# The second mixture of a four-layer kernel as 30 routed f32 tiles in two lists, in place of eight dense experts

**Trace summary.** The page is one execution under the profiler, slowest core; times in us unless marked ns, Lnnn a source line. Parts: engine busy times, 40 slices in busy tenths (PEclk is TensorE's granted clock), DMA queues, the critical chain, the costliest instruction groups (busy, mean ns, idle before and its releaser), DMA issues.

```text
span 1393.2 us, 23503 instructions
## 1 busy us (share of the span) xinstructions
PE 1301.3 (93%) x7218; PEld 1087.1 (78%) x7218; DVE 986.2 (71%) x2337; ACT 817.6 (59%) x2029; POOL 683.2 (49%) x709
## 2 busy tenths in 40 slices
PE   6999999997899999989999799999999999999894
PEld 3556888885688888778887488888887888888783
DVE  7997556666877777745557577878778787876753
ACT  6964222334666767764222577776787777785363
POOL 1111555542343444434551246666777776765453
PEclk9999999999999999999999999999999999999897
DMA  6224555552201011011110594000321010032283
GB/s 234 83 95 125 167 183 166 166 185 68 85 32 61 32 53 39 1 46 39 49 42 23 164 335 122 1 1 17 84 107 32 31 62 31 32 128 98 95 299 105
DMA packets 73077, 129.42 MB, mean 93 GB/s; under 512 B 7381, under 2 KB 36713, under 8 KB 72460
## 3 DMA queue, kind: packets, MB, share of 16 engines
q1 hardware_dynamic: 67963, 118.66, 26.1%
q0 software_dynamic: 4432, 8.43, 1.9%
q10 hardware_dynamic: 576, 1.05, 0.2%
HBM read 86.75 MB, written 43.32 MB: 93 GB/s over the span
## 4 chain that ended last, share of the span: by engine, by line
PE 73%; DVE 12%; ACT 5%; issue 5%; POOL 3%; DMA 1%; SPq 0%; another core or an unknown queue 0%; POOLq 0%; ACTq 0%; DVEq 0%
PE ps L1448 9%; PE ps L1581 9%; PE ps L1554 9%; PE ps L1532 7%; PE ps L1599 7%; PE ps L1392 6%; PE ps L1564 5%; PE ps L1462 5%; PE ps L1543 3%; PE ps L1408 3%; PE ps L1218 3%; PE ps L1790 2%; POOL urs L955 2%; DVE usum L3063 1%; ACT probs L2237 1%
## 5 line engine op out<-in xcount | busy, mean ns | idle before, releaser
L962 POOL TENSOR_TENSOR probs<-probs,prec 128x512 f32<-128x512 f32 x192 | 202.3, 1054 | 284.8 <-DVE prec L3099 284.7
L2237 ACT ACTIVATE probs<-ps,nmax 128x256 f32<-128x256 f32 x384 | 178.8, 472 | 178.0 <-DVE nmax L3092 119.4
L1554 PE MATMUL ps<-k_feat,q_feat 128*128 128x256 f32 x768 | 198.4, 381 | 2.6 <-ACT q_feat L2227 1.9
L1581 PE MATMUL ps<-probs_t,v_tok 128*128 128x256 f32 x768 | 197.7, 380 | 0.2 <-ACT ob L2256 0.2
L955 POOL TENSOR_TENSOR urs<-uve,neg_half 128x4 f32<-128x4 f32 x136 | 137.0, 1007 | 55.5 <-DVE uve L3064 44.7
L1554 PEld LDWEIGHTS ps<-k_feat,q_feat 128*128 128x128 f32 x768 | 136.8, 190 | 16.8 <-issue 3.5
L1581 PEld LDWEIGHTS ps<-probs_t,v_tok 128*128 128x128 f32 x768 | 130.9, 190 | 10.6 <-ACT probs_t L2246 0.4
L1564 PE MATMUL ps<-ident,probs 128*128 128x128 f32 x768 | 116.3, 274 | 17.2 <-ACT probs_t L2246 16.3
L1564 PEld LDWEIGHTS ps<-ident,probs 128*128 128x128 f32 x768 | 92.1, 140 | 50.2 <-issue 22.4
L2246 ACT ACTIVATE probs_t<-ps 128x512 f32<-128x512 f32 x192 | 115.4, 601 | 0.9 <-PE ps L1564 0.9
L2156 ACT ACTIVATE gated<-ps 128x512 f32<-128x512 f32 x48 | 28.7, 598 | 136.0 <-PE ps L1448 134.0
(11 more groups left out here) (429 smaller groups left out, 3686.4 us busy)
## 6 DMA issues: line engine op xcount, KB each, us to landing
rows_in<-zero_rows SPq DMA_DIRECT2D x3, 5200.0 KB, 35.2
tile_w<-in_l3f_w SPq DMA_DIRECT2D x21, 385.5 KB, 7.1
w<-in_l1f_w SPq DMA_DIRECT2D x24, 256.0 KB, 5.2
spread_w<-we_dram SPq DMA_DIRECT2D x16, 384.0 KB, 3.6
kv_cross<-kv_out SPq DMA_DIRECT2D x20, 256.0 KB
kv_first<-kv_out SPq DMA_DIRECT2D x16, 256.0 KB
spread_w<-we_dram SPq DMA_DIRECT2D x16, 256.0 KB, 4.1
w<-in_l2f_w SPq DMA_DIRECT2D x8, 512.0 KB
```

The source lines that it names most:

```text
L962: pool.tensor_tensor(p3, p3, spread(prec[g % 3][:, :], [P, TB, S]), ALU.mult)\
L1554: mm = pe.matmul(ps[g % 2][:, j * S:(j + 1) * S], q_feat[:, h, j * P:(j + 1) * P], k_feat[:, kv, :], start=True, stop=True)
L1581: mm = pe.matmul(ps[6][:, 0:S], v_tok[:, tb, kv * P:(kv + 1) * P], probs_t[g % 2][:, tb, :], start=tb == 0, stop=tb == TB - 1)
L2237: ins = act_e.activation(probs[g % 4][:, j, :], ps[g % 2][:, j * S:(j + 1) * S], ACT.Exp, bias=nmax[g % 3][:, j:j + 1], **kw, accum_out=ps ...
```

**Starting point.**

| quantity | value |
|---|---|
| median of 3 runs (lowest, highest) | 1389.5 us (1389.11, 1389.65) |
| span of the profiled execution | 1393.2 us, of which PE is busy 1301.3 (93%) |
| last product of L2X ends | 612.1 us |
| first and last product of the dense mixture | 620.4 and 756.1 us |
| first scores of L3X | 788.0 us |

**Task.**

```python
logits32 = einsum('gsd,de->gse', rms_normed(x) * ..., router_logits)
_, choices = jax.lax.approx_max_k(logits32, k=2)            # 2 of 8 experts for each token
sorted_xs = x_flat[xs_indices, :]                           # tokens by expert
gate_out = jax.lax.ragged_dot(sorted_xs, w_gate, ...)       # 256 -> 2 x 256
activation = jax.nn.gelu(gate_out[:, 0, :]) * gate_out[:, 1, :]
expert_outputs = jax.lax.ragged_dot(activation, linear, ...)  # 256 -> 256
out = einsum('blkd,blk->bld', expert_outputs[back] * scale, combine_weights)
```

**Patch.** The dense second mixture is replaced by routed tiles of 128 rows in f32, one product each in place of three. There are two lists: token tiles 0 to 5 make the first 19 tiles, token tiles 6 and 7 the other 11. In each list the first eight tiles belong to experts 0 to 7, whose weights (768 KB each) are loaded during L2X and stay; the 11 and 3 "later" tiles take whatever expert has more rows, with a fresh load of 768 KB each into one of four buffers (`MID_SETS`). The number of tiles does not depend on the data. Per tile PE makes two transposes (`mid_turn`), eight products 128x128 (`mid_gates`) and two 128x256 (`mid_down`); ACT copies, applies gelu and weights the output; DVE multiplies (`mid_prod`); POOL writes the rows to DRAM. Routing of the first six token tiles moves into the last steps of L2X; that of the last two into tiles 4 to 12. POOL puts rows into the lists with 16 indirect transfers (12 before the first tile, one each after the writes of tiles 11 to 14), and SP zeroes the lists during L2X (8 transfers).

Other work moves: the eight `HIGH_SELF` pieces go from L2X to tiles 12 to 20; the layer norm of batches 0 to 2 for L3X goes into tiles 24 to 32, that of batch 3 to steps 0 to 7 of L3X; the load of the self attention's output weights (2 MB) goes to L3X's opening and its split to steps 2 to 10 (ACT in four pieces, POOL in eight). The late context products stay in the opening, one step earlier. The diff, cut to its core (blank lines left out):

```diff
-KV_LATE_AT = ((-6, -4, -3), (-5, -4, -4, -3, -3, -2))
+KV_LATE_AT = ((-6, -4, -3), (-6, -5, -5, -4, -4, -3))
...
+MID_TILES = ((0, 19), (19, 30))
+MID_LATER = (11, 3)
...
+MID_RING = 8
+MID_SETS = 4
...
+                    if j >= MID_RING:
+                        sp.wait_ge(*mid_at("act", j - MID_RING + 1))
+                    sp.dma_start(mid_x[j % MID_RING][:, :], mid_rows[bass.ds(block, 1)].rearrange("n p d -> p (n d)"))\
+                        .then_inc(mid_rows_loaded(j)[0], 16)
...
+                def later(i):
+                    if i >= MID_SETS:
+                        sp.wait_ge(*mid_at("down", mid_tile_of(i - MID_SETS) + 1))
+                    sp.dma_start(mid_more_w[i % MID_SETS][:, :], T["l2f_w"][bass.ds(experts_of[i], 1)].rearrange(
+                        "e p n -> p (e n)")).then_inc(mid_weights_loaded(mid_tile_of(i))[0], 16)
...
+                sp.wait_ge(*mid_at("placed", 16 * CHOICES * 3 * TB))
+                for j in range(MID_RING):
+                    rows(j)
+                experts_of, blocks = registers(0)
+                sp.wait_ge(s["out_ready"], L2X.total)
+                for i in range(MID_SETS):
+                    later(i)
+                store_kv(len(KV_ALL) - KV_GAPS[2], len(KV_ALL) - KV_GAPS[2] + KV_WITH_MID, kv_late)
+                first_b = MID_TILES[1][0]
+                for j in range(MID_RING, first_b):
+                    rows(j)
+                    i = j - MID_RING - 3 + MID_SETS
+                    if MID_SETS <= i < MID_LATER[0]:
+                        later(i)
+                sp.wait_ge(*mid_at("placed", 16 * CHOICES * NT))
+                for j in range(first_b, first_b + MID):
+                    rows(j)
+                more = registers(1)
+                experts_of, blocks = experts_of + more[0], blocks + more[1]
+                for i in range(MID_LATER[0], sum(MID_LATER)):
+                    later(i)
+                for i in range(4):
+                    sp.wait_ge(*mid_put_all(first_b, i))
+                kv_all_stored(len(KV_ALL) - KV_GAPS[2] + KV_WITH_MID)
+                for b in range(3):
+                    load_mid_got(b)
+                for j in range(first_b + MID, MID_ALL):
+                    rows(j)
+                store_kv(len(KV_ALL) - KV_GAPS[2] + KV_WITH_MID, len(KV_ALL) - 3, kv_late)
+                for i in range(4):
+                    sp.wait_ge(*mid_put_all(MID_ALL, i))
+                load_mid_got(3)
...
-            expert_weights(L2F, layer_done, 5)
-            store_kv(len(KV_ALL) - KV_GAPS[2], len(KV_ALL), kv_late)
...
+            mid_fixed_weights()
+            mid_tiles()
+            sp.wait_ge(shift_ready, LAST_LN * B + 3)
+            for n in range(4):
+                sp.dma_start(wsets[1]["o"][:, 4 * n:4 * n + 4, :], T["l3s_o"][:, 4 * n:4 * n + 4, :])\
+                    .then_inc(lw["wo_in"], 16)
+            store_kv(len(KV_ALL) - 3, len(KV_ALL), kv_late)
...
+                if t == 65:
+                    pool.wait_ge(*mid_at("zeroed", 16 * MID_ZERO_AT))
+                    pool.wait_ge(*mid_at("places", 1))
+                if 65 <= t < 69:
+                    mid_scatter(2)
...
+            mid_scatter(4)
...
+            root_mean_square(2)
+            for j in range(MID_ALL):
+                pool.wait_ge(*mid_at("out", j + 1))
+                pool.indirect_dma_start(mid_out[:, :], bass.IndirectOffsetOnAxis(ap=mid_to[:, j:j + 1], axis=0),
+                                        mid_y[j % 4][:, :], None, bounds_check=CHOICES * NTOK - 1,
+                                        oob_is_err=False).then_inc(mid_signal(f"put{j % 4}"), 16)
+                if j == 11:
+                    pool.wait_ge(*mid_at("places", 4))
+                if 11 <= j < 15:
+                    mid_scatter(1)
+                if j in (22, 23, 24):
...
-            experts(L2F)
...
+            def mid_turn(j):
+                pe.wait_ge(*mid_rows_loaded(j))
+                if j >= 2:
+                    pe.wait_ge(*mid_at("copied", j - 1))
+                for kb in range(KB):
+                    mm = pe.transpose(ps[j % 2][:, kb * P:(kb + 1) * P], mid_x[j % MID_RING][:, kb * P:(kb + 1) * P],
+                                      ident[:, :])
+                mm.then_inc(mid_signal("turned"), 1)
+            def mid_gates(j):
+                pe.wait_ge(*mid_at("copied", j + 1))
+                pe.wait_ge(*mid_weights_loaded(j))
+                if j >= 2:
+                    pe.wait_ge(*mid_at("act", j - 1))
+                w = mid_weights(j)[:, 0:MID_GU].rearrange("p (k g f) -> p k g f", k=KB, g=2)
+                for g in range(2):
+                    for fb in range(2):
+                        for kb in range(KB):
+                            at_ = (2 * g + fb) * P
+                            mm = pe.matmul(ps[2 + j % 2][:, at_:at_ + P], w[:, kb, g, fb * P:(fb + 1) * P],
+                                           mid_feat[j % 2][:, kb, :], start=kb == 0, stop=kb == KB - 1)
+                mm.then_inc(mid_signal("gates"), 1)
+            def mid_down(j):
+                pe.wait_ge(*mid_at("act", j + 1))
+                if j >= 2:
+                    pe.wait_ge(*mid_at("out", j - 1))
+                w = mid_weights(j)[:, MID_GU:MID_W].rearrange("p (k d) -> p k d", k=2)
+                for fb in range(2):
+                    mm = pe.matmul(ps[6 + j % 2][:, 0:D], mid_act[:, j % 3, fb * P:(fb + 1) * P], w[:, fb, :],
+                                   start=fb == 0, stop=fb == 1)
+                mm.then_inc(mid_signal("down"), 1)
...
+            mid_turn(0)
+            for j in range(MID_ALL + 2):
+                if j + 1 < MID_ALL:
+                    mid_turn(j + 1)
+                if j < MID_ALL:
+                    mid_gates(j)
+                if j == 2:
+                    pe.wait_ge(at["l2x"]["y_added"], B)
+                if j == 4:
+                    turn_part(SECOND_LN, 3, h_mid, quantised, SECOND_LN * B, ps[4])
+                if j == 6:
+                    mid_logits(2)
+                if j == 10:
+                    mid_ranks(2)
+                if j >= MID_ALL - 1:
+                    b = j - MID_ALL + 1
+                    turn_part(LAST_LN, b, h_late, quantised, (LAST_LN - 1) * B + b + 1, ps[4 + b % 2])
+                if j >= 2:
+                    mid_down(j - 2)
+            pe.wait_ge(*mid_at("out", MID_ALL))
+            keys_values(KV_LATE_FIRST[1], ps[0:2])
...
+            for j in range(MID_ALL + 3):
+                if j < MID_ALL:
+                    mid_copy(j)
+                if 1 <= j <= MID_ALL:
+                    mid_gelu(j - 1)
+                if j >= 3:
+                    mid_weighted(j - 3)
+                if j == 2:
+                    centre_part(SECOND_LN, 3, h_mid)
+                if j == 5:
+                    second_copy(3, ps[4])
+                if j == 10:
+                    mid_exp(2)
+                if 12 <= j < 20:
+                    high_self(j - 12)
+                if MID_ALL - 2 <= j < MID_ALL + 1:
+                    centre_part(LAST_LN, j - MID_ALL + 2, h_late)
+                if MID_ALL + 1 <= j:
+                    copy_late(LAST_LN, j - MID_ALL - 1)
+            copy_late(LAST_LN, 2)
...
-            act_e.activation(w_high["o"][:, :, :], wsets[1]["o"][:, :, :], ACT.Copy).then_inc(lw["wo_hi"], 1)
...
+                if t in (2, 4, 6, 8):
+                    p = (2, 4, 6, 8).index(t)
+                    part = slice(4 * p, 4 * p + 4)
...
+                        act_e.wait_ge(lw["wo_in"], 64)
+                    act_e.activation(w_high["o"][:, part, :], wsets[1]["o"][:, part, :], ACT.Copy)\
+                        .then_inc(lw["wo_hi"], 1)
...
+                if 3 <= t < 11:
+                    i = t - 3
+                    low = low_output(wsets[1]["o"], slice(2 * i, 2 * i + 2), i // 2 + 1)
...
+            def mid_prod(j):
...
+                if j >= 3:
+                    v.wait_ge(*mid_at("down", j - 2))
+                v.tensor_tensor(mid_act[:, j % 3, :], ps[2 + j % 2][:, 2 * P:4 * P], mid_gated[:, j % 2, :], ALU.mult)\
+                    .then_inc(mid_signal("act"), 1)
...
+            mid_map(0)
...
+            mid_squares(2)
+            for j in range(MID_ALL):
+                mid_prod(j)
+                if j == 8:
+                    mid_best_two(2)
+                if j == 9:
+                    mid_masks(2)
+                if j == 10:
+                    mid_marked(2)
+                if j == 11:
+                    mid_places(2)
+                if j == 12:
+                    mid_map(1)
+                if 13 <= j < 21:
+                    low_self(j - 13)
+                if j in (24, 25, 26):
+                    mid_add(j - 24)
+                    part_moments(LAST_LN, j - 24)
+                if j in (26, 27, 28):
+                    part_shift(LAST_LN, j - 26)
...
-                late_norms(LAST_LN, t)
+                if t == 0:
```

(71 more changed lines are left out.)

837 lines of the change are left out of this document (446 added, 391 removed).

**Outcome.** Change in run time: +0.82%.

The changed kernel took 1402.06 us (median of 4 runs, 1398.61 to 1404.68), the kernel before 1389.58 beside it (4 runs, 1389.11 to 1390.48). The ratio is 1.0082, with a 95% interval of 1.0064 to 1.0101; by the medians it is 12.5 us slower. The profiled execution of the changed kernel has a span of 1401.0 us; its own time was 1402.74.

A forecast was written before the change was run, and what follows sets the result against it. PE was taken to bound the dense mixture (busy 135.5 of 135.7 us). Block +5.0, start +1, opening -4.5 and first steps +2 summed to +3.5 us, so 1393 us; own range 1385 to 1400, whole range 1376 to 1405.

The forecast's parts named there:

- rival A: Tiles 12 to 18: low clock holds for each waiting round's whole work, costing 17 us; 1399.5 us, chance 0.17.
- tile work, clock at the first tile, DVE's extra work: Block of 30 tiles: 92.3 us without waits, 1.5 for PE's low first clock, 1 for DVE's adds and moments.
- seven waits: Tiles 12 to 18: PE waits for rows queued behind a 768 KB weight load, 5.05 us each, 35.4 in all.
- low clock in these rounds: Tiles 12 to 18: PE's work after each gap begins at the low clock, 1.5 us each, 10.5 in all.
- block against the dense one: Routed second mixture: 140.7 us with waits and clock, against 135.7 for the dense one, +5.0.
- start: Before the first tile: twelve scatters on POOL from about 602 put the first gates at about 621.5, +1 us.
- opening of L3X: From the last down product to the first scores: layer norm work done in the last tiles saves 4.5 us.
- first steps of L3X: DVE's add and moments of batch 3 and the output weights' split on ACT and POOL cost +2 us.
- the row's rate: Loads before tiles 12 to 18: trace rate of 337 GB/s gives 4.9 us for refill and rows.

The follow-up runs named there:

- The first experiment: Changed kernel with SP issuing the rows of tiles 12 to 15 before the first refill and later refills behind rows four tiles further on; 1368.23 us, ratio 0.9838.
- the half refill: Changed kernel with the seven weight refills of tiles 12 to 18 cut to 384 KB from 768 KB, the other half left out; 1391.42 us, ratio 1.0005.

**Why the prediction was right in sign and 9 us short.**

The measured 1402.06 lies above the range that the forecast had for itself (1385 to 1400) and near rival A's 1399.5; it is within the whole range, to 1405, by the width that A gave it.

| term | predicted | measured |
|---|---|---|
| tile work, clock at the first tile, DVE's extra work | 94.8 | 92.4 |
| seven waits | 35.4 | 33.9 |
| low clock in these rounds | 10.5 | 17.8 |
| block against the dense one | +5.0 | +8.4 |
| start | +1 | +7.8 |
| opening of L3X | -4.5 | -6.5 |
| first steps of L3X | +2 | +4.9 |
| sum | +3.5 | +14.6 |

The block runs from the first gates (628.20) to the end of the last down product (772.25, by the pitch of its four instructions). The clock's term is 7 x (5.42 - 2.87), the busy time of a round against that of a tile at full clock; the tile work is what is left of 144.05. The start is 628.20 against 620.41, the opening 25.4 us against 31.9, and the first steps are the +4.7 of the text above and 0.2 that came later. The sum is read directly too: the last scores of L3X begin at 1281.56, where they began at 1266.97 before. The terms erred both ways: clock, start and first steps took 17.0 us more than expected, tile work, waits and opening 5.9 less, so the nearness of the total is in part luck.

**The waits.** The mechanism and its price were right (4.84 for 5.05), and so was the list of tiles. The first experiment shows the cause, the half refill the bytes. For the load's way the Trainium skill's estimate of 4.1 us (DMA: Bandwidth & Descriptors, Anatomy of one DMA) stood against 4.9 from rows. From the refill's issue at 661.46 to the transposes at 666.22 it took 4.76, so the row's rate was the better one here.

**The clock.** This is the step that failed most: "I take 1.5, near the row, as work after a gap begins low and can recover before it ends". In the changed kernel it does not recover in time: the transposes and gates of all seven rounds run at the lower of the two levels (gates 3.62 us for 1.95), and only the end of the down product is back up (1.50 to 1.62 us, where this shape takes 1.03 at the full clock and took 1.91 at the low one in the earlier trace rows). It cost 2.55 each. That is rival A's mechanism, whose 2.4 came from the earlier trace rows. The one gap of the earlier trace rows was followed by much work without another gap, while here the next gap comes when the tile is done. The rule of the Trainium skill named under rival A (TensorE: Matmul & The Clock Gate, HAM oscillation) agrees with the trace of the changed kernel: all seven rounds have gaps (4.84 us) longer than their work at full clock (2.87), and all began low. It does not agree with the half refill, whose gaps of 3.62 to 3.80 us are longer than that work too: two of its seven rounds ran at the full clock, and there the measurement decides. The 21 idle products show that it is the idle time that does it.

**The start.** "Which can begin with the routing of the first four tiles near the end of the heads, about 602" was wrong by 6 us. The places were ready at 607.1, behind the last heads' own work on DVE, and POOL's first scatter came at 608.16. The number and pitch of scatters (12 at 1.27 expected, 1.26 seen) and the way behind them held. The earlier routing did not bring the start forward, as it put the places ahead of the last heads' own work on the same DVE. The size of this term is that of one profile: in the other experiments with the old routing the first gates began from 626.36 to 627.92, which makes the start 6.0 to 7.5. L2X itself ended at 614.1, 1.8 us later than before; it was expected to stay, and the scatters hide it.

**Opening and first steps.** The opening gave 2 us more than expected. The first steps cost more than twice the 2 us: the text had the split of the weights there, but as a small part beside DVE's moments; what could be moved out of these steps is 3.5 alone.

**What the sum doesn't show.** At the last scores the two profiled executions are 14.6 us apart, at their ends 7.8, the medians 12.5. The third mixture behind the last scores, which the change doesn't touch, took 126.2 us in the profile of before and 119.4 after. In the ten profiles of the experiments it was 118.8 to 123.3. So the profile of before had a long third mixture, and that by about as much as the profile stood above its median. This distance is about 5.5 us and not 3.7: the runs take some 1.8 us more than the span of their profile (1402.74 and 1401.0 here), so a run with a span of 1393.2 takes about 1395. The forecast put the +3.5 us on the median, so it does not move by this. What makes that stage vary was not tried, and there is only one profile of before.

**What to carry to other kernels.**

In an in-order queue a load that waits makes every load behind it wait, so put the loads whose readers are next ahead of refills that wait for a consumer; here the order of a few lines was worth 34 us of 1402. Price a wait on TensorE with the work behind it at the lower clock, where the next gap comes when that work ends: here it was so in all rounds with gaps of 4.84 us, and in part of those with gaps of 3.6 to 3.8. An edit that moves work out of a stage is judged by the time at the end of all the work it moved, not by the stage that it left. Work moved out of a stage where it was hidden has to be priced on each engine of the stage that gets it.

**What was not expected of the hardware.**

- Work that does nothing can pay: 21 unused products per gap, 4.85 us of them, took 13.9 us off the changed kernel, since the sixteen gate products behind them took 1.95 us in place of 3.62.
- A single gap of 4.08 us (before tile 19, in the kernel with the rows ahead) made the sixteen products behind it take 3.51 us; one tile later they took 1.95 again.
- Seven gaps between 3.62 and 3.80 us, with the same work between them, had the sixteen gate products behind them at anything from 1.95 to 3.62 us (half refill).
- Identical code of the third mixture differed by 7.4 us between profiles (118.8 to 126.2).
